# Sharing the opening transfers of a four-layer kernel between SyncE's and ScalarE's DMA queues

**Profile.** How to read it: one execution, slowest core, us unless ns; L and a number is a source line. 1 busy time by engine, 2 the same in 40 slices (tenths; PEclk the granted TensorE clock), 3 DMA queues, 4 the chain that set the end, 5 groups by cost and what they waited for, 6 DMA issues and landing times.

```text
span 495.5 us, 6518 instructions
## 1 busy us (share of the span) xinstructions
PE 490.9 (99%) x2184; PEld 405.0 (82%) x2184; DVE 355.7 (72%) x576; ACT 173.1 (35%) x266; POOL 2.1 (0%) x8
## 2 busy tenths in 40 slices
PE   8999999999999999999999999999999999999997
PEld 7788888888888888888888888888888888888885
DVE  4887998658675879665868678857676764666664
ACT  5745233235342233333443323332534122333330
POOL 0010000000000000000000000000000000000000
PEclk9999999999999999999999999999999999999999
DMA  8822421511322102322322110152132200130001
GB/s 299 356 98 101 144 75 33 197 63 63 129 70 99 43 0 70 114 91 74 118 86 104 42 42 26 54 175 84 63 108 82 95 13 1 63 124 4 0 1 42
DMA packets 16865, 42.73 MB, mean 86 GB/s; under 512 B 8656, under 2 KB 8656, under 8 KB 16848
## 3 DMA queue, kind: packets, MB, share of 16 engines
q1 hardware_dynamic: 15120, 38.58, 22.4%
q10 hardware_dynamic: 1728, 3.93, 2.2%
HBM read 39.62 MB, written 2.10 MB: 84 GB/s over the span
## 4 chain that ended last, share of the span: by engine, by line
PE 98%; DMA 1%; DVE 0%; SPq 0%; issue 0%; DVEq 0%
PE act_ps L215 10%; PE act_ps L217 10%; PE lin_ps L217 10%; PE lin_ps L215 10%; PE act_ps L216 10%; PE lin_ps L216 10%; PE out_ps L217 9%; PE out_ps L215 9%; PE out_ps L216 9%; PE aux_ps L217 1%; PE aux_ps L215 1%; PE aux_ps L216 1%; DMA w_raw<-w_dram 1%; PE aux_ps L379 1%; PE aux_ps L388 1%; PE aux_ps L393 1%
## 5 line engine op out<-in xcount | busy, mean ns | idle before, releaser
L464 ACT ACTIVATE act_out<-act_ps 128x512 f32<-128x512 f32 x96 | 57.4, 598 | 254.4 <-PE act_ps L217 247.0
L516 DVE SCALAR_TENSOR_TENSOR hid_f<-act_out,cur_mix,lin_ps 128x512 f32<-128x512 f32 x64 | 47.7, 746 | 73.2 <-PE lin_ps L217 73.2
L529 DVE TENSOR_TENSOR hid_l<-hid_f,hid_h 128x512 fp32r<-128x512 f32 x112 | 77.6, 693 | 3.9
L439 DVE TENSOR_TENSOR ring_l<-raw,ring_h 128x768 fp32r<-128x768 f32 x80 | 76.2, 952 | 0.0
L433 ACT ACTIVATE ring_h<-raw 128x768 fp32r<-128x768 f32 x80 | 66.9, 838 | 0.0
L527 DVE CAST hid_h<-hid_f 128x512 fp32r<-128x512 f32 x112 | 47.9, 427 | 4.6
L215 PE MATMUL act_ps<-x_h,ring_h 128*128 128x512 f32 x128 | 50.5, 394 | 0.0
L217 PE MATMUL act_ps<-x_l,ring_h 128*128 128x512 f32 x128 | 49.9, 390 | 0.0
L215 PE MATMUL lin_ps<-x_h,ring_h 128*128 128x512 f32 x128 | 49.8, 389 | 0.0
L217 PE MATMUL out_ps<-hid_l,ring_h 128*128 128x512 f32 x128 | 49.8, 389 | 0.0
L217 PE MATMUL lin_ps<-x_l,ring_h 128*128 128x512 f32 x128 | 49.8, 389 | 0.0
(11 more groups left out here) (179 smaller groups left out, 804.1 us busy)
## 6 DMA issues: line engine op xcount, KB each, us to landing
raw<-w_dram SPq DMA_DIRECT2D x44, 768.0 KB, 4.3
w_raw<-w_dram SPq DMA_DIRECT2D x4, 512.0 KB, 6.7
out_dram<-out_sb ACTq DMA_DIRECT2D x8, 256.0 KB, 2.0
x_f<-x_dram ACTq DMA_DIRECT2D x3, 512.0 KB, 4.0
w_t<-w_blocks SPq DMA_DIRECT2D x48, 16.0 KB, 1.8
x_f<-x_dram SPq DMA_DIRECT2D x2, 256.0 KB, 8.6
const_sb<-consts_dram SPq DMA_DIRECT2D x1, 258.0 KB, 6.4
out_sb<-consts_dram ACTq DMA_DIRECT2D x1, 256.0 KB, 2.8
```

What stands on the lines that cost most here:

```text
L439: eng.tensor_tensor(l, src, h.bitcast(F32), ALU.subtract).then_inc(weight_split, 1)
L464: nc.scalar.activation(act_out[:, par, :], act_ps[par][:, :], ACT.Gelu_apprx_tanh).then_inc(act_done, 1)
L516: ins = nc.vector.scalar_tensor_tensor(out=hid_f[:, par, :], in0=act_out[:, par, :], scalar=cur_mix[:, e:e + 1], in1=lin_ps[par][:, :], op ...
L529: nc.vector.tensor_tensor(hid_l[:, buf, :], hid_f[:, par, :], hid_h[:, buf, :].bitcast(F32), ALU.subtract).then_inc(hid_split, 1)
```

**Starting point.**

- time, median of 3 runs: 497.7 us (497.08 to 497.81)
- the profiled execution: 497.6 us, span 495.5 us
- PE busy: 490.9 us (99%)
- DVE busy, ACT busy: 355.7 us (72%), 173.1 us (35%)
- chain that ended last: PE 98%, DMA 1%
- raw loads, 768 KB each, issue to landing: 4.3 us median over the kernel, 4.1 us the shortest in the first 50 us
- L0 loads, 512 KB each, issue to landing: 6.7 us median
- first x halves, 256 KB each, issue to landing: 8.6 us median

**Reference program.**

```python
# L0: one 256x256 weight for each batch, mixed from 8 groups by cond_8, then masked
x = x + einsum('bnt,bot->bno', x, einsum('bg,got->bot', y, weight * mask)) + bias
# L1: base weight plus 8 LoRA experts of rank 16
x = x + x @ W_base.T + b_base + 2.0 * einsum('bter,eor,be->bto', einsum('btc,erc->bter', x, As), Bs, w)
# L2: the expert with the largest cond_8 of the batch, hidden size 512
x = x + (silu(x @ wu.T + bu) * (x @ wg.T + bg)) @ wd.T + bd
# L3: a shared gated MLP of hidden size 1024, plus the two best of 8 experts, weighted
x = x + sum_e w_e * mlp_e(x) + mlp_shared(x)
```

**Patch.** The loads of the way in are dealt out to the two queues. SyncE keeps the table, L0 loads 0 and 2 and the mask. ScalarE's queue gets, behind the LoRA tables, L0 load 1, the L1 base weight, L0 load 3, and, after ScalarE's copy of the turned LoRA table, the two halves of the first `x`. SyncE waits for L0 load 3 to land before it issues the L2 biases and the first chunks.

```diff
+        def load_w0(eng, i):
+            g0, g1 = W0_LOADS[i]
+            eng.dma_start(w0_raw[:, g0:g1, :], w0[:, g0:g1, :]).then_inc(w0_loaded[i], 16)
+
         @block.sync
         def _(sp):
...
             sp.dma_start(tab_sb[:, :, :], tab).then_inc(tab_loaded, 16)
-            load_w0(0)
-            load_w0(1)
+            load_w0(sp, 0)
             sp.dma_start(const_sb[:, C_MASK:C_W], consts[:, LORA + C_MASK:LORA + C_W]).then_inc(mask_loaded, 16)
-            load_w0(2)
-            sp.dma_start(const_sb[:, C_W:], consts[:, LORA + C_W:]).then_inc(base_loaded, 16)
-            load_w0(3)
-            sp.dma_start(x_f[:, 0, :], x[:, 0, 0, :]).then_inc(first_x, 16)
-            sp.dma_start(x_f[:, 1, :], x[:, 0, 1, :]).then_inc(x_moved, 16)
-
+            load_w0(sp, 2)
+
+            sp.wait_ge(w0_loaded[3], 16)
             sp.wait_ge(ids_found, 1)
...
         @block.scalar
         def _(act):
             act.dma_start(lora_sb[:, 0:LORA], consts[:, 0:LORA]).then_inc(lora_loaded, 16)
+            load_w0(act, 1)
             nc.scalar.activation(table_probe[:, :], ones[:, 0:1], ACT.Exp).then_inc(tables_warm, 1)
+            act.dma_start(const_sb[:, C_W:], consts[:, LORA + C_W:]).then_inc(base_loaded, 16)
+            load_w0(act, 3)
...
             nc.scalar.activation(lora_sb[:, C_AT:C_AT + KD * P], lin_ps[0][:, 0:KD * P], ACT.Copy).then_inc(a_t_stored, 1)
+            act.dma_start(x_f[:, 0, :], x[:, 0, 0, :]).then_inc(first_x, 16)
+            act.dma_start(x_f[:, 1, :], x[:, 0, 1, :]).then_inc(x_moved, 16)
             for b in range(1, B):
                 scale_b(act, b)
```

More of the change, by code:

```diff
@@ L683, in _ @@
         def _(sp):
-            def load_w0(i):
-                g0, g1 = W0_LOADS[i]
-                sp.dma_start(w0_raw[:, g0:g1, :], w0[:, g0:g1, :]).then_inc(w0_loaded[i], 16)
             sp.dma_start(tab_sb[:, :, :], tab).then_inc(tab_loaded, 16)
-            load_w0(0)
-            load_w0(1)
+            load_w0(sp, 0)
             sp.dma_start(const_sb[:, C_MASK:C_W], consts[:, LORA + C_MASK:LORA + C_W]).then_inc(mask_loaded, 16)
-            load_w0(2)
-            sp.dma_start(const_sb[:, C_W:], consts[:, LORA + C_W:]).then_inc(base_loaded, 16)
-            load_w0(3)
-            sp.dma_start(x_f[:, 0, :], x[:, 0, 0, :]).then_inc(first_x, 16)
-            sp.dma_start(x_f[:, 1, :], x[:, 0, 1, :]).then_inc(x_moved, 16)
+            load_w0(sp, 2)
+            sp.wait_ge(w0_loaded[3], 16)
             sp.wait_ge(ids_found, 1)
```

**Forecast.** The prediction took the arrival of the L0 groups, then TensorE's work, as the bound. Load 2's delay of 1.2 us, less 0.4 for a faster start and 0.3 at the x split, gave +0.5 us: 498.2 us, range 497.0 to 499.3.

**Outcome.** New time over old: 1.0052, so slower.

The changed kernel takes 500.91 us (median of 22 executions, 498.16 to 503.07), the kernel before 497.76 us (22 executions, 496.49 to 498.49): ratio 1.0052, 95% interval 1.0039 to 1.0065. It is slower, and its executions fall into two sorts that the median hides. The column "mean clock" is the granted TensorE clock over the whole span.

A forecast was written before the change was run, and what follows sets the result against it.

The forecast's parts named there:

- carry the delay unchanged: Stages after the way in: said to stay TensorE-bound and pass the delay on as it is, +0.5 us.
- The forecast of +0.5 us at full clock: Whole kernel: net delay of +1.2 - 0.4 - 0.3 = +0.5 us, giving 498.2 us.
- a later load 2: L0 group 5: starts about 1.2 us later, as 0.5 MB more comes ahead of load 2 at 398 GB/s.
- a faster start: Early loads: 398 instead of 309 GB/s over 2 us brings back 0.18 MB or 0.4 us.
- the split of x: Loading of the first x in halves: perhaps some tenths won, entered in the sum as 0.3 us.
- Which transfers hold up the chain: L0 loads: ScalarE's base weight and part of load 3 delay load 2, so group 5 starts about 1.2 us later.
- Load 3 and x: Way in: both end behind the same bytes as before, at about 11.7 and 13.2 us.
- Load 1: Start of the L0 chain: comes about 0.3 us later, from the sharing of the two queues.
- The chunks: First weight chunks: issued at about 13.2 us, first there at 17.3 us; said to cost little.
- The rival named in the prediction: Early stretch at 400 GB/s or more, load 2 not held up: load 1 onward 1 us earlier, 496.6 us; faster side 0.2.

The follow-up runs named there:

- the first experiments: Four kernels on one chip: changed kernel again 500.70 us, its idle stretch filled 498.28, kernel before with 0.7 us gap 498.95, changed kernel with early chunks 500.84.

**Why the prediction was wrong.**

- **The main cause.** The loss is TensorE's clock. In the changed kernel TensorE runs out of work ahead of L0 group 5 and waits for load 2, 0.85 us in one profile and 1.36 us in another. In 14 of 22 executions the mean granted clock was 0.990 to 0.996, and these took 501.62 us (median); the 8 at 0.999 or 1.000 took 498.30 us. A profile of the low sort shows the clock at 0.50 (1.2 instead of 2.4 GHz) from about 12.2 to 19.0 us and the first long product 3.06 us later. With seven products put into the wait, which compute nothing that is used, and nothing else changed, all 10 executions kept the full clock and took 498.28 us, against 500.70 us without them and 498.33 us for the kernel before on the same chip.
- **The step that failed.** The prediction said that the later stages "carry the delay unchanged". It turned a late transfer into a shift of the same length and put at nothing, without a reason, what a wait of TensorE does to TensorE's own clock; no rival named it either. The shift itself was small: 0.5 us between two profiles at full clock (19.16 to 19.69 us). The other 2.6 us of the median (500.91 - 498.30) are the clock. The profile of the kernel before gave no warning: its recorded clock is 1.00 all through the way in, and its TensorE waited 0.52 us for load 1 and not at all at group 5.
- **The forecast of +0.5 us at full clock: right in size, and partly by luck.** The executions at full clock have a median of 498.30 us, where 498.2 us was forecast. But the sum behind it was 1.2 us for a later load 2, less 0.4 us for a faster start, less 0.3 us at the split of x. Measured between the two profiles at full clock were 0.64 us for load 2, and 0.11 us won back from the start of group 5 to the first long product (9.31 to 9.20 us). On the chip of the first experiments there was no shift at all: 498.26 us at full clock against 498.33 us for the kernel before.
- **Which transfers hold up the chain: half right.** The prediction had load 2 come 1.2 us later than in the kernel before, by the bytes of ScalarE's queue. Between the two profiles it was 0.64 us (9.83 to 10.47 us), and two more profiles with the old transfers, taken with an added wait of TensorE, have load 2 only at 10.61 and 10.79 us; that it comes later than before is thus not shown. What the company on the second queue costs shows against another kernel: with load 1 alone on ScalarE's queue load 2 landed at 9.27 us (one profile, on another chip) against 10.27 to 10.47 us in four with all loads dealt out, so base weight, load 3 and x on that queue hold it up by 1.0 to 1.2 us. On a queue's share the Trainium skill's page "DMA: Bandwidth & Descriptors", section "Queues, rings and completion order", says that each DMA engine takes turns between the queues that have work; the trace agrees: load 2, the end of 1.3 MB on SyncE's queue, landed at about 10.45 us, and load 3, the end of 1.5 MB on ScalarE's queue, at about 10.7 us (issued at 2.20 us, landed 8.5 us later).
- **Load 3 and x were forecast unmoved** at 11.7 and 13.2 us, and came at about 10.7 and 11.38 us. It gained nothing, as TensorE took up group 7, which needs load 3, only at 12.75 us.
- **Load 1 had the wrong sign.** It was forecast 0.3 us later. It was there by 7.03 us in a profile where TensorE was ready for it, at least 0.86 us before the 7.89 us of the kernel before. Two queues filled the start better than one: from 4 to 6 us 392 instead of 309 GB/s, and 392 to 405 GB/s in all five profiles with load 1 on ScalarE's queue against 213 to 309 GB/s in the three without. This is where TensorE's wait at group 5 comes from. In the kernel before, load 2 came about 1.9 us behind load 1 (7.91 and 9.83 us on VectorE's waits), and TensorE's work between the two, from 8.03 to 9.85 us, filled that time. In the changed kernel load 2 comes 3.3 us or more behind load 1 (at about 7.1 and 10.45 us in the profile at full clock), and the same work does not fill it.
- **The chunks: right.** The prediction said that issuing the first weight chunks later costs little. With SyncE's wait for load 3 taken out, so that they are issued early again, the median was 500.84 us, and the one execution at full clock took 498.20 us against 498.30 us, so the late chunks cost nothing that shows.
- **The rival named in the prediction** (a faster start, 496.6 us) shows in part with load 1 alone moved to ScalarE's queue: median 497.22 us, 1.1 us under the kernel before beside it, with an interval of the ratio that still holds 1 (0.9953 to 1.0006).

**What to carry to other kernels.**

Where TensorE is the bound, read a transfer that will come later as an idle stretch of TensorE and not only as a shift: here a wait of 0.85 to 1.36 us in a stage of 20 us went with 3 us more in most executions. Ask not only when each transfer lands but how far apart two of them land, against the work that lies between them. Look at the granted clock of every execution before explaining a median, since two sorts of executions with a gap between them (498.2 to 498.6 and 500.0 to 503.1 us) are no noise. Take more than one profile before reading a shift of half a microsecond in a transfer: the old transfers alone put load 2 anywhere from 9.83 to 10.79 us. When loads are dealt out to two queues, keep what the bound engine needs next free of company, and deal out load by load: one load moved here was at least harmless, all of them cost 0.5%.

**What the runs showed of the hardware that was not expected.**

- A short wait was followed, in part of the executions, by half the clock, and for much longer than the wait: after 1.36 us of idle TensorE ran at 0.50 for about 7 us. The mean clock of 0.993 says the same: 0.7% of 499.2 us is 3.5 us lost, or 7 us at half.
- The same program falls or does not fall from one execution to the next. Executions with a mean clock of 0.997 or less: changed kernel 14 of 22 and 6 of 10; the same without SyncE's wait for load 3 5 of 6; with the idle stretch filled by seven products 0 of 10; kernel before with 0.7 us more idle 1 of 10, with a wait of 1.4 to 1.5 us 3 of 6; load 1 alone moved 2 of 10; kernel before 1 of 42. Most of the low executions have no profile, so the wait in them is not known. The Trainium skill's page "TensorE: Matmul & The Clock Gate", Part 1, says that the unthrottled clock is what activity earns and that the moment of the change varies from run to run because the monitor is not started with the kernel. The traces agree that the moment varies: the four products of the first LoRA merge, which no edit touched, took 2.08 us in the first profile of the changed kernel, 1.70 us in the second, and 1.13 us in that of the kernel before with the short gap.
- The three profiles in which the clock fell are those in which these products were quickest, that is, in which it had risen earliest (1.70, 1.13 and 1.13 us; 1.76 to 2.08 us in the five others). In the changed kernel the earlier rise brought TensorE to group 5 0.61 us sooner and so made its wait 1.36 instead of 0.85 us. That this is why one execution falls and another does not is a guess from eight profiles; no run tests it.
- The length of a wait alone does not decide. In the two profiles of the kernel before with an added wait, TensorE had already stood idle for 2.06 and 2.30 us ahead of group 3, up to about 8.8 and 9.0 us, and the clock still read 1.00 until about 13.8 us, 2.3 and 1.5 us after the shorter wait at group 5 had ended.
- The changed kernel falls in 20 of 32 executions, the kernel before with a wait of 1.4 to 1.5 us in 3 of 6, which these counts cannot tell apart, and with one of 0.7 to 0.8 us in 1 of 10. Why that last count is so low was not settled. In the changed kernel the early load 1 puts all of TensorE's idle time into one stretch between 9 and 10.5 us, in the kernel before it is split around group 3; whether that is the reason, the runs do not tell.
- The recorded PEclk reads 1.00 from the first microsecond on, while the warm-up products of 256 columns take 3.14 us for 14, or 0.22 us each; the seven of the same kind at 9.46 us took 0.94 us, or 0.13 us each. The first microseconds' clock has to be read from durations.
